# Adding two biases inside the products, copying out on ScalarE, and a re-planned order in a fused residual block kernel

## Chip, core and metric

The kernel runs on one core of one Trainium2 chip. The metric is device time in microseconds (us) of one execution. Where a time is counted from the start, it is from the first instruction of the profiled execution.

## What is computed

Four residual blocks follow one another on x, 4 batches of 256 tokens with 128 features: a hyperbolic attention block with its feed-forward part (L0), a mixture of experts with eight experts of which two are taken for each token (L1), a product with a projection of the condition (L2), and a causal attention with one additional image token (L3). The change touches L3 alone; its core is

```python
B, S, _ = word_hidden_states.shape
qkv = word_hidden_states @ c_attn_w + c_attn_b
q_word, k_word, v_word = jnp.split(qkv, 3, axis=-1)
img = image_hidden_states[:, None, :]
k_img = img @ uk_w.T + uk_b
v_img = img @ uv_w.T + uv_b
...
scores = jnp.einsum('bhqd,bhkd->bhqk', q, k) / jnp.sqrt(jnp.float32(HDIM))
scores = jnp.where(causal[None, None], scores, jnp.float32(MASK_OUT))
...
attn = jax.nn.softmax(scores, axis=-1)
out = jnp.einsum('bhqk,bhkd->bhqd', attn, v)
out = out.transpose(0, 2, 1, 3).reshape(B, S, EMBED)
out = out @ c_proj_w + c_proj_b
```

There are 16 heads of 8 features. The biases c_attn_b (384 numbers) and c_proj_b (128) are random, not zero.

## The kernel before

Tokens lie on the 128 partitions in T = 8 tiles; batch b has tiles 2b and 2b + 1, and half h of the tokens (batches 2h and 2h + 1) has four. All data stay in SBUF. The work is cut into named stages, each with the batch or half it works on, and ORDER (line 72) is one list of them. Every engine's program walks this list and does its own part of each stage, in that order, so the list sets the queue of every engine at once. SyncE does the loads at the start, the rows of maxima (maxT) and the stores (out).

PSUM has eight banks. Four form a ring: each use takes the bank whose last use lies furthest back in ORDER, TensorE waits until that use was emptied, and the engine that empties it signals. The other four are two pairs, for the scores T of the first attention, the maxima M and the scores U of the second.

The stages that matter here, with their engines:

- vectors (TensorE L751, VectorE L1169 and L1170) turns the condition and small vectors; adacols makes columns of the modulation; norm, atanh, variance, center (VectorE; roots on GpSimd, called POOL, L472; logarithms on ScalarE) normalize; features (TensorE L812, ScalarE L601) turn the tokens into features; qkv and qkvsquares, qkvsums, heads, heads2, parts1, parts2 and stacks form exact bf16 three-way splits of Q and K.
- T b g (TensorE L873, ScalarE L651) are scores and exponentials of four heads, Tvalues (TensorE L895, VectorE L1353) their products with V, Tdone the turned result (TensorE L909, VectorE L1374).
- result, vsquares, mobius, tanh, share, sum are the Moebius addition: mobius asks POOL for a root (L519), tanh runs on ScalarE (L683), share scales on ScalarE (L689), sum adds on VectorE (L1465). gu, usum2, f2norm and f2 are the feed-forward part.
- w12a and w12b merge feed-forward weights; w12b's last reader of the raw weights wf1 and w12 is TensorE, and VectorE empties its bank (L1195). consts (POOL L414) makes constants of the gates. utt (TensorE L1000 to L1006, ScalarE L705 to L709) makes the L2 vector: a product, a gelu, a product, a copy, products, a copy. img b (TensorE L1061, VectorE L1572) makes keys and values of the image token.
- logits, router, router2, shared, rw1, gateT, gate, downs, down are the experts, x3 (TensorE L1056, ScalarE L725) the L2 addition.
- qkv3 h (TensorE L833) makes Q, K and V of L3, and VectorE adds the biases while it copies them out of PSUM (L1579, L1581). image (POOL L479) multiplies with the image key. M b g (TensorE L1080 to L1087, VectorE L1594) are the row maxima, maxparts splits them (VectorE L1609 to L1621), maxT sends them as rows through SyncE. U b g, Uvalues, Udone repeat the attention with the causal mask on POOL (L512). outT turns the result, out (TensorE L1110 and L1113) multiplies with the output weights onto x, and VectorE adds the bias while it copies out (L1632). SyncE stores.

POOL's program is in the order of its list too: a root that VectorE asks for is answered when all POOL work listed ahead of it is done. ScalarE loads a table (L542) where the next function is not in the loaded one.

## Time and profile before

| what | us |
|---|---|
| time of the kernel before, median of 3 runs | 256.49 |
| its runs | 254.38, 256.65, 256.49 |
| the profiled execution | 254.75 |
| span of the profiled execution, first to last instruction | 253.0 |
| TensorE, products busy | 192.9 |
| VectorE busy | 183.1 |
| ScalarE busy | 151.5 |
| POOL busy | 80.8 |

The profiled execution took 1.75 us more than its span, for what lies before the first and after the last instruction. TensorE's busy time counts modelled ends of pipelined products, so a busy TensorE is not one at its peak. The program is a long dependent chain with several engines near full in turn, so shares over the whole span say little; stretches have to be read one by one.

### The profile page before, as it was taken

The numbers are of one execution on the slowest core, as the hardware profiler recorded it, in microseconds if no ns is written. First come the engines' busy times: TensorE is split into PE (matmuls) and PEld (weight loads), VectorE is DVE, ScalarE is ACT, GpSimd is POOL, SyncE is SP. The second block draws the span as 40 slices with busy tenths as digits, with TensorE's granted clock in tenths as the row PEclk, the third lists the DMA queues.
The fourth block names the chain that finished last, engine by engine and source line by source line (L and its number), as shares of the span: only waits on it lengthen the run. The fifth ranks groups of instructions, "written<-read, shape, count | busy, mean of one in ns | idle before, by whom it ended". The sixth has DMA issues, their size and how long they took to land.

```text
span 253.0 us, 4843 instructions
## 1 busy us (share of the span) xinstructions
PE 192.9 (76%) x1681; PEld 117.1 (46%) x1681; DVE 183.1 (72%) x629; ACT 151.5 (60%) x299; POOL 80.8 (32%) x127
## 2 busy tenths in 40 slices
...
PEclk9999999999999855655556999999999999999999
...
GB/s 202 139 260 89 0 3 1 3 3 0 3 1 3 0 0 1 1 1 3 0 0 1 0 0 3 0 1 3 0 0 6 0 8 0 3 25 5 5 1 65
DMA packets 8684, 5.29 MB, mean 21 GB/s; under 512 B 1774, under 2 KB 8276, under 8 KB 8660
## 3 DMA queue, kind: packets, MB, share of 16 engines
...
q10 hardware_dynamic: 76, 0.02, 0.0%
...
## 4 chain that ended last, share of the span: by engine, by line
PE 36%; DVE 34%; ACT 13%; issue 7%; POOL 6%; DMA 1%; DVEq 0%; ACTq 0%
ACT PT L651 7%; DVE mword L1594 7%; PE PS L895 4%; PE PS L1048 3%; PE PS L850 3%; PE PS L909 2%; PE PS L833 2%; POOL root_y L472 2%; PE PS L812 2%; ACT stackT L640 2%; PE PS L1087 2%; PE PS L873 1%; DMA x<-in_x 1%; DVE u L1411 1%; PE PS L987 1%
## 5 line engine op out<-in xcount | busy, mean ns | idle before, releaser
L651 ACT ACTIVATE PT<-PS 128x1024 f32<-128x1024 f32 (+1 forms) x64 | 55.2, 925 | 1.3 <-PE PS L873 1.2
L895 PE MATMUL PS<-PT,V 128*32 128x256 f32 (+1 forms) x512 | 30.8, 358 | 5.6 <-POOL PT L512 2.9
L472 POOL TENSOR_TENSOR root_y<-root_s,minus_half 128x4 f32<-128x4 f32 (+1 forms) x14 | 15.9, 1136 | 47.9 <-DVE root_s L1148 36.7
L1594 DVE TENSOR_REDUCE mword<-PS 128x6 f32<-128x768 f32 x32 | 28.9, 948 | 2.3 <-PE PS L1087 2.3
L512 POOL TENSOR_SCALAR_AFFINE_SELECT PT<-PT 128x512 f32<-128x512 f32 x32 | 20.8, 655 | 20.3 <-ACT PT L651 19.5
L873 PE MATMUL PS<-stackT 48*128 48x256 bf16 (+2 forms) x256 | 21.1, 260 | 6.9 <-ACT PT L651 4.3
L451 POOL TENSOR_TENSOR raw<-QK,stack 128x256 f32<-128x256 f32 x16 | 11.3, 714 | 33.4 <-ACT stack L626 30.1
L895 PEld LDWEIGHTS PS<-PT,V 128*32 128x32 f32 x512 | 13.6, 109 | 17.5 <-POOL PT L512 5.2
L873 PEld LDWEIGHTS PS<-stackT 48*128 48x128 bf16 (+1 forms) x256 | 8.2, 94 | 22.0 <-ACT PT L651 11.9
L850 PE MATMUL PS<-ident,stack 128*128 128x128 bf16 x256 | 15.7, 219 | 1.6 <-POOL stack L462 1.6
L519 POOL TENSOR_TENSOR root_y<-root_s,minus_half 128x8 f32<-128x8 f32 x4 | 6.6, 1643 | 32.3 <-DVE root_s L1424 32.3
L640 ACT ACTIVATE stackT<-PS 128x1024 bf16<-128x1024 bf16 x16 | 15.6, 1038 | 1.3 <-PE PS L850 1.3
L850 PEld LDWEIGHTS PS<-ident,stack 128*128 128x128 bf16 x256 | 14.4, 98 | 3.9 <-POOL stack L462 2.9
L987 PE MATMUL PS<-uT,wT 128*128 128x512 f32 x32 | 15.5, 631 | 0.5 <-DVE stackT L1558 0.4
L659 ACT ACTIVATE OT<-PS 128x256 f32<-128x256 f32 x16 | 6.2, 390 | 15.3 <-PE PS L895 15.2
L542 ACT ACT_TABLE_LOAD x10 | 12.8, 1283 | 3.5 <-issue 3.3
L462 POOL TENSOR_TENSOR stack<-raw,stack 128x256 bf16<-128x256 f32 x16 | 11.1, 710 | 6.5 <-ACT stack L633 4.4
L1087 PE MATMUL PS<-later,ident 128*128 128x256 bf16 x64 | 12.5, 278 | 0.0
L953 PE MATMUL PS<-ones,stackT 128*128 128x1 f32 x16 | 3.7, 353 | 11.0 <-DVE stackT L1472 11.0
L1080 PE MATMUL PS<-stackT 51*128 51x256 bf16 x64 | 9.0, 280 | 3.7 <-DVE mword L1594 2.5
L725 ACT ACTIVATE uT<-PS,tcol 128x256 f32<-128x256 f32 x4 | 1.7, 471 | 16.6 <-PE PS L1056 16.6
L1348 DVE COPY stackT<-PS 128x1024 bf16<-128x1024 bf16 x16 | 10.4, 683 | 0.6 <-PE PS L850 0.5
...
## 6 DMA issues: line engine op xcount, KB each, us to landing
...
```

The source lines that it names most:

```text
L451: c.do(g.tensor_tensor(resid[:, i, tiles(b), :].rearrange("p t (h d) -> p (t h) d", d=HD), QK[:, i, tiles(b), :].rearrange("p t (h d) -> p ...
L472: c.do(g.tensor_tensor(roots(root_y, h), roots(root_s, h), minus_half[:, 0:n], ALU.pow), s["root_answered"])
L512: c.do(g.affine_select(out=blocks, in_=blocks, compare_op=ALU.is_ge, fill=0.0, base=0, pattern=[[0, 2], [0, 2], [1, P]], channel_multiplie ...
L542: a.preload_act_table_set(sets[0])
L640: c.do(a.activation(stackT[:, b // HB, 1, :, n0:n0 + P], rbank16(P, *use).rearrange("p (c n) -> p c n", c=CH), ACT.Copy), ring.emptied_by( ...
L651: c.do(a.activation(PT[:, i % NPT, :, 0:width], pbanks(name, b, gr, j)[:, :, 0:width], ACT.Exp, scale=INV_SQRT_HD), pair.emptied_by(name, ...
L850: m = t_.transpose(rbank16(P, *use)[:, ch * P:ch * P + P], stack[:, i, RT * (b % HB) + r, 2 * ch:2 * ch + 2, :].rearrange("p h k -> p (h k ...
L873: m = t_.matmul(pbanks(name, b, gr, j)[:, e, kc * S:kc * S + S - q0], stackT[r, b // HB, 1, ch, q + kc * P:q + kc * P + P], stackT[r, b // ...
L895: m = t_.matmul(PS[32 * j:32 * j + 32, RING + ring.place(*use), q0:S], V[:, RT * b + kc, 4 * gr + j, :], PT[:, i % NPT, j % 2, kc * S:kc * ...
L987: ring.filled(t_.matmul(rbank(*use), w, uT[:, HN * h:HN * h + HN], start=True, stop=True), *use)
L1087: m = t_.matmul(out[:, e, 0:4 * P].rearrange("p (k n) -> p k n", k=2)[:, :, 0:P], ident16[:], bc(later16[:], 1, 2), start=False, stop=True ...
L1594: c.do(v.tensor_reduce(mword[:, b, :, 2 * ch:2 * ch + 2].rearrange("p k e -> p e k"), src[:, :, 0:3 * P].rearrange("p e (k n) -> p e k n", ...
```

## The change

The biases of qkv3 and out no longer come in while VectorE copies out of PSUM. POOL makes, in a new stage bias3, 96 rows of which three are in use (0, 32 and 64): the three bf16 parts of the four bias vectors laid end to end (rows3, 512 columns), and a selector pick3 with ones in the same three rows. One more bf16 product per tile, pick3 turned against rows3, adds the whole bias to each token's row in PSUM. ScalarE then copies Q, K, V and the output out; VectorE has no part in qkv3 and out any more. bias3 uses the raw weights' place as scratch and so waits for w12b. ORDER is new from end to end.

```diff
@@ ORDER @@
-pads; norm 0 2; atanh 0 2; vectors; variance 0 2; adacols; center 0 2; clip 0 0; clip2 0 0; features 0 0; features 0 1; features 0 2;
-features 0 3; usum 0; qkv 0; qkvsquares 0; usum 1; clip 0 1; qkvsums 0; heads 0; qkv 1; heads2 0; weights 0; clip2 0 1; weights 1;
...
-result 0; vsquares 0 0; result 1; w12b; Tvalues 2 3; vsquares 0 1; mobius 0 0; T 3 1; tanh 0 0; Tvalues 3 0; T 3 2; Tdone 2; Tvalues 3 1;
-share 0 0; sum 0 0; norm 1 0; T 3 3; img 0; Tvalues 3 2; Tvalues 3 3; atanh 1 0; Tdone 3; out_squares 1; heads_out 1; utt; variance 1 0;
-center 1 0; heads_out2 1; resultT 2; resultT 3; features 1 0; consts; heads_out3 1; features 1 1; result 2; result 3; vsquares 0 2;
...
-gate 0; tanh 1 1; share 1 1; down 0; x3 0; sum 1 1; x1T 2; x1T 3; logits 1; router 1; qkv3 0; parts1 1 0; router2 1 0; parts1 1 1;
-router2 1 1; router2 1 2; parts2 1 0; router2 1 3; shared 1; router2 1 4; router2 1 5; router2 1 6; router2 1 7; router2 1 8; parts2 1 1;
-rw1 1; router2 1 9; router2 1 10; router2 1 11; stacks 1 0; router2 1 12; router2 1 13; router2 1 14; router2 1 15; stacks 1 1; M 0 0;
-M 0 1; router2 1 16; M 0 2; gateT 1; M 0 3; gate 1; image 0; M 1 0; maxparts 0 0; maxparts 0 1; maxparts 0 2; maxparts 0 3; maxparts 0 4;
-maxparts 0 5; maxparts 0 6; downs 1; down 1; M 1 1; maxT 0; x3 1; M 1 2; eimg 0; qkv3 1; parts1 1 2; U 0 0; parts2 1 2; img 2; M 1 3;
...
-maxparts 3 6; Uvalues 2 2; U 3 0; Uvalues 2 3; U 3 1; Uvalues 3 0; U 3 2; Uvalues 3 1; U 3 3; outT 1; Udone 2; Uvalues 3 2; Uvalues 3 3;
-eimg 3; outT 2; Udone 3; out 1; out 2; outT 3; out 3
+norm 0 2; vectors; pads; atanh 0 2; adacols; variance 0 2; center 0 2; features 0 0; features 0 1; features 0 2; usum 0; clip 0 0;
+clip2 0 0; qkv 0; qkvsquares 0; qkvsums 0; heads 0; weights 0; weights 1; ada 0; weights 2; weights 3; heads2 0; parts1 0 0; features 0 3;
...
+heads_out3 0; result 0; vsquares 0 0; result 1; vsquares 0 1; mobius 0 0; Tvalues 2 3; w12b; bias3; Tvalues 3 0; Tdone 2; tanh 0 0; T 3 1;
+share 0 0; sum 0 0; norm 1 0; T 3 2; Tvalues 3 1; T 3 3; atanh 1 0; Tvalues 3 2; Tvalues 3 3; Tdone 3; out_squares 1; variance 1 0;
+heads_out 1; center 1 0; features 1 0; heads_out2 1; heads_out3 1; resultT 2; resultT 3; result 2; features 1 1; vsquares 0 2; result 3;
+vsquares 0 3; mobius 0 1; img 0; img 1; gu 0; img 2; utt; tanh 0 1; share 0 1; sum 0 1; norm 1 1; atanh 1 1; clip 1 0; clip2 1 0;
...
+usum2 1; tanh 1 0; gu 1; clip 1 1; share 1 0; sum 1 0; clip2 1 1; f2norm 1; f2norm2 1; f2 2; x1T 0; x1T 1; router 0; f2 3; router2 0 0;
+logits 0; shared 0; router2 0 1; router2 0 2; router2 0 3; router2 0 4; router2 0 5; router2 0 6; router2 0 7; vsquares 1 2; rw1 0;
...
+gateT 0; vsquares 1 3; mobius 1 1; gate 0; tanh 1 1; share 1 1; down 0; sum 1 1; x3 0; x1T 2; x1T 3; router 1; logits 1; router2 1 0;
+router2 1 1; router2 1 2; shared 1; router2 1 3; router2 1 4; qkv3 0; router2 1 5; router2 1 6; rw1 1; router2 1 7; parts1 1 0;
+router2 1 8; router2 1 9; router2 1 10; parts1 1 1; router2 1 11; router2 1 12; router2 1 13; router2 1 14; router2 1 15; router2 1 16;
+gateT 1; gate 1; parts2 1 0; parts2 1 1; downs 1; down 1; stacks 1 0; stacks 1 1; M 0 0; x3 1; M 0 1; M 0 2; M 0 3; M 1 0; image 0;
+maxparts 0 0; maxparts 0 1; maxparts 0 2; maxparts 0 3; maxparts 0 4; maxparts 0 5; qkv3 1; parts1 1 2; maxT 0; parts1 1 3; M 1 1; M 1 2;
+img 3; parts2 1 2; U 0 0; U 0 1; parts2 1 3; stacks 1 2; M 1 3; maxparts 0 6; maxparts 1 0; image 1; Uvalues 0 0; U 0 2; maxparts 1 1;
...
+maxparts 3 6; Uvalues 2 1; U 2 3; Uvalues 2 2; U 3 0; outT 0; Uvalues 2 3; U 3 1; eimg 2; eimg 3; out 0; Uvalues 3 0; U 3 2; Uvalues 3 1;
+U 3 3; Udone 2; Uvalues 3 2; Uvalues 3 3; outT 1; Udone 3; out 1; outT 2; outT 3; out 2; out 3
@@ POOL @@
+            def bias_rows():
+                src, rest, part = bias[:, O_CA:O_CA + 4 * D], wf1[:], w12[:].rearrange("p c n -> p (c n)").bitcast(BF16)[:, 0:4 * D]
+                pool.wait_ge(ld_bias, LD_BIAS)
+                ring.wait_emptied(pool, "w12b", 0)
+                c.do(g.memset(pick3[:], 0.0))
+                c.do(g.tensor_copy(rows3[:], src))
+                c.settle()
+                for i in range(3):
+                    c.do(g.memset(pick3[32 * i:32 * i + 1, :], 1.0), s["rows3_made"])
+                    c.settle()
+                c.do(g.tensor_tensor(rest, src, rows3[:], ALU.subtract))
+                c.settle()
+                c.do(g.tensor_copy(part, rest))
+                c.settle()
+                c.do(g.tensor_tensor(rest, rest, part, ALU.subtract))
+                c.settle()
+                c.do(g.tensor_copy(rows3[32:64, :], part[32:64, :]), s["rows3_made"])
+                c.settle()
+                c.do(g.tensor_copy(rows3[64:96, :], rest[64:96, :]), s["rows3_made"])
+                c.settle()
@@ ScalarE @@
+            def qkv3(h):
+                for i in range(HT):
+                    t, use = HT * h + i, ("qkv3", h, i)
+                    ring.wait_full(act, *use)
+                    src = rbank(*use)
+                    c.do(a.activation(QK[:, :, t, :], src[:, 0:2 * D].rearrange("p (i d) -> p i d", i=2), ACT.Copy), s["qk_ready1"])
+                    c.do(a.activation(V[:, t, :, 0:HD], src[:, 2 * D:3 * D].rearrange("p (h d) -> p h d", d=HD), ACT.Copy), ring.emptied_by(*use))
+            def out(b):
+                use = ("out", b, 0)
+                ring.wait_full(act, *use)
+                c.do(a.activation(x[:, tiles(b), :], rbank(*use)[:, 0:S].rearrange("p (r d) -> p r d", r=RT), ACT.Copy), ring.emptied_by(*use))
@@ TensorE @@
             def qkv3(h):
                 ring.wait_emptied(pe, "x3", h, 0)
+                if h == 0:
+                    pe.wait_ge(s["rows3_made"], 5)
                 for t in range(HT):
-                    project(uT, wca[:], HT * h + t, "qkv3", h, t)
+                    use, t0 = ("qkv3", h, t), (HT * h + t) * P
+                    ring.wait_to_fill(pe, *use)
+                    o = rbank(*use)[:, 0:3 * D]
+                    t_.matmul(o, uT[:, t0:t0 + P], wca[:], start=True, stop=False)
+                    ring.filled(t_.matmul(o, pick3[0:96, :], rows3[0:96, 0:3 * D], start=False, stop=True), *use)
...
                     t_.matmul(o, uT[:, t0:t0 + P], ident[:], start=True, stop=False)
+                    t_.matmul(o, pick3[0:96, :], rows3[0:96, 3 * D:4 * D], start=False, stop=False)
@@ VectorE: qkv3 (L1574) and out (L1629) removed @@
```

## Rows read from the trace of the kernel before

**Rows 1.** The page: granted clock in 40 slices, in tenths; shares of the chain.
```profile
PEclk9999999999999855655556999999999999999999
...
PE 36%; DVE 34%; ACT 13%; issue 7%; POOL 6%; DMA 1%; DVEq 0%; ACTq 0%
```
**Rows 2.** Stretches: bounds, length; PE, PEld, DVE, ACT, POOL busy (instructions); clock; DMA.
```profile
158.25:172.14 13.89, 13.45 (x88) 7.90 (x90) 12.84 (x50) 11.02 (x16) 7.50 (x12) 1.00 0.00 1
172.14:227.90 55.76, 48.70 (x496) 23.43 (x494) 50.45 (x92) 24.14 (x39) 18.43 (x32) 1.00 0.02 5
227.90:242.28 14.38, 12.44 (x196) 6.97 (x200) 4.93 (x21) 13.91 (x27) 10.79 (x17) 1.00 0.02 4
```
**Rows 3.** Groups by line: operation, count, then busy time and mean ns of one.
```profile
L659 ACT ACTIVATE OT<-PS 128x256 f32<-128x256 f32 x16 | 6.2, 390 | 15.3 <-PE PS L895 15.2
...
L1552 DVE TENSOR_TENSOR stackT<-stackT,PS 128x512 f32<-128x512 f32 x8 | 4.9, 675 | 0.5 <-PE PS L1035 0.5
...
L1579 DVE TENSOR_TENSOR QK<-PS,bias 128x256 f32<-128x256 f32 x8 | 3.3, 418 | 0.4 <-PE PS L833 0.4
...
L479 POOL TENSOR_TENSOR xn<-QK,ada 128x512 f32<-128x512 f32 x2 | 2.5, 1270 | 0.0
...
L1581 DVE TENSOR_TENSOR V<-PS,bias 128x128 f32<-128x128 f32 x8 | 2.2, 279 | 0.0
```
**Rows 4.** Timeline of ScalarE around the first tanh: start, duration; idle before in brackets.
```profile
75.41 1.94 ACT L651 ACTIVATE PT<-PS 128x1024 f32<-128x1024 f32 x2 [0.37 <-PE PS L873]
...
78.66 0.20 ACT L683 ACTIVATE tok<-tok 128x4 f32<-128x4 f32 x1
```
**Rows 5.** Timeline of TensorE: the second half's gates, shared and routed down products.
```profile
178.88 1.03 PE L1035 MATMUL PS<-stackT,spread 24*128 24x512 bf16 x4
...
180.94 1.97 PE L1042 MATMUL PS<-stackT,wT 128*128 128x512 f32 x4
...
182.74 3.60 PE L1048 MATMUL PS<-stackT,wT 128*128 128x512 f32 x8
```
**Rows 6.** Timeline of POOL and VectorE beside each other near 203 us.
```profile
202.40 1.23 POOL L512 TENSOR_SCALAR_AFFINE_SELECT PT<-PT 128x512 f32<-128x512 f32 x2
...
203.11 0.56 DVE L1615 TENSOR_TENSOR mres<-mtok,m 128x32 f32<-128x32 f32 x1
203.71 0.18 DVE L1617 CAST m<-mres 128x32 bf16<-128x32 f32 x1
```
**Rows 7.** Timeline of the front, several engines.
```profile
7.52 0.17 DVE L1226 TENSOR_SCALAR tok<-root_s 128x8 f32<-128x8 f32 x1
...
8.11 0.30 PE L751 MATMUL PS<-ident,rows 38*128 38x38 f32 x1 [8.11 <-DMA rows<-in_mask_Bx1x1xS_ff]
...
9.98 0.43 DVE L1170 COPY condB<-cols 128x512 f32<-128x512 f32 x1
...
35.38 1.94 ACT L651 ACTIVATE PT<-PS 128x1024 f32<-128x1024 f32 x2
```
**Rows 8.** Timeline of VectorE, and of TensorE in utt, from 89 to 100 us.
```profile
89.70 0.69 DVE L1380 TENSOR_REDUCE hs<-xn 128x64 f32<-128x512 f32 x1 [0.78 <-ACT xn L665]
...
93.00 0.16 DVE L1253 TENSOR_TENSOR tok<-tok,root_y 128x4 f32<-128x4 f32 x1 [1.19 <-POOL root_y L472]
...
93.27 1.85 PE L1006 MATMUL PS<-cols,condB 128*128 128x8 f32 x8
...
99.44 0.78 DVE L1415 TENSOR_TENSOR xn<-u,ada 128x256 f32<-128x256 f32 x1
```
**Rows 9.** Timeline of VectorE at the first half's logits.
```profile
134.18 0.19 DVE L1493 TENSOR_TENSOR rt<-PS,router_t 128x32 f32<-128x32 f32 x1 [2.29 <-PE PS L982]
```
**Rows 10.** Timeline of TensorE: begin of out 1 and out 2, begin of outT 3.
```profile
245.50 0.39 PE L1110 MATMUL PS<-ident,uT 128*128 128x128 f32 x2
...
247.29 0.42 PE L812 MATMUL PS<-ident,att 128*128 128x128 f32 x2
```
**Rows 11.** Busy times, as in rows 2, from gu 1 to the rise of the clock.
```profile
121.87:137.80 15.93, 15.93 (x61) 13.81 (x62) 9.55 (x50) 6.39 (x19) 3.65 (x3) 0.50 0.00 0
```

More of the change, by code:

```diff
@@ L81 @@
-share 0 0; sum 0 0; norm 1 0; T 3 3; img 0; Tvalues 3 2; Tvalues 3 3; atanh 1 0; Tdone 3; out_squares 1; heads_out 1; utt; variance 1 0;
-center 1 0; heads_out2 1; resultT 2; resultT 3; features 1 0; consts; heads_out3 1; features 1 1; result 2; result 3; vsquares 0 2;
-vsquares 0 3; usum2 0; mobius 0 1; tanh 0 1; share 0 1; sum 0 1; norm 1 1; atanh 1 1; clip 1 0; gu 0; variance 1 1; clip2 1 0; f2norm 0;
-center 1 1; f2norm2 0; f2 0; f2 1; features 1 2; features 1 3; img 1; vsquares 1 0; vsquares 1 1; mobius 1 0; gu 1; tanh 1 0; share 1 0;
@@ L93 @@
-maxparts 1 0; parts1 1 3; Uvalues 0 0; U 0 1; img 3; parts2 1 3; U 0 2; stacks 1 2; maxparts 1 1; maxparts 1 2; maxparts 1 3; maxparts 1 4;
-maxparts 1 5; Uvalues 0 1; U 0 3; stacks 1 3; maxT 1; M 2 0; M 2 1; image 1; M 2 2; Uvalues 0 2; U 1 0; M 2 3; Uvalues 0 3; U 1 1;
-maxparts 1 6; maxparts 2 0; maxparts 2 1; maxparts 2 2; maxparts 2 3; maxparts 2 4; Uvalues 1 0; maxparts 2 5; M 3 0; Uvalues 1 1; U 1 2;
-Udone 0; U 1 3; M 3 1; outT 0; maxT 2; M 3 2; out 0; M 3 3; Uvalues 1 2; U 2 0; Uvalues 1 3; U 2 1; Uvalues 2 0; U 2 2; maxparts 2 6;
```

46 lines of the change are left out of this document (18 added, 28 removed).

## Prediction

> **What bounds the kernel now.** I read the page first: the digits of the granted clock in its 40 slices [rows 1]. They stand at full speed except from some 82 to 139 us, where they lie near half, the lower of the two levels, 1.2 GHz. Then the chain of work that ended last [rows 1]. No engine owns it: TensorE has 36%, VectorE 34%, ScalarE 13%. So I cut the span where the chain changes hands and took busy times by stretch [rows 2]. From the logits of the second half of the tokens (158.25) to the first maxima of the image attention (172.14, stage M 0 0) TensorE is busy 13.45 of 13.89 us and VectorE 12.84: both are full. From there to the last maxima (227.90) VectorE is busy 50.45 of 55.76 us, so it sets the pace, with 5.3 us idle. From 227.90 to 242.28 ScalarE is busy 13.91 of 14.38: the last eight groups of exponentials. The reader should see that taking work off VectorE pays in the second of these stretches alone, and that work put on TensorE costs in the first, on ScalarE in the third.
>
> **The exchange itself.** VectorE loses eight pairs of additions and four of the output: 8 x (0.418 + 0.279) = 5.6 us, and 4 x 0.42 = 1.7 us priced as the 256-element addition [rows 3]. ScalarE takes the same twelve over. Its 256-element copy out of PSUM takes 0.39 us [rows 3], one of 128 not more, not less than the 0.2 us of its smallest operation [rows 4]; I take 0.3. The four tiles of half 1 (2.8 us) are hidden if ScalarE is free at the time: now it is busy 24.14 of 55.76 us in that stretch [rows 2]. Were it not, they cost 2.8.
>
> TensorE gets 16 more bf16 products. No row shows one of 384 columns. Below, nothing, if it slips in beside the next weights; above, the 1.03 us that four bf16 products of 512 columns with 24 rows span make 0.26 each [rows 5]. I take 0.17, since it has three quarters of those columns, and 0.1 for the short ones. Four before M 0 0 lie on a full TensorE: 0.7 us. Their new wait for the bias rows costs nothing: POOL has made them some 70 us earlier, and with that cover gone TensorE would stand for the 5.5 us of the next paragraph.
>
> POOL gets the ten operations of bias3. Two subtractions at 1.27 us, the row of 128x512 with two inputs [rows 3], and four copies between 0.62, a one-input pass over as much (1.23 for two [rows 6]), and 1.27; I take 0.62, the row with as few inputs. With an estimated 0.5 for the four fills that is 5.5 us, or 8.1 at most. It begins after w12b, behind the root of mobius 0 0, and the next on POOL is the root of norm 1 0, some 7.5 us later by the order now. So the engine's own time costs nothing in the middle case; at 8.1 us norm's root waits 0.6.
>
> **Its neighbours on VectorE.** In [rows 6] VectorE's subtraction of 32 elements takes 0.56 us while a POOL pass runs, and ends as that pass ends; an operation of that size that meets a gap takes 0.18. So a POOL pass that reads SBUF holds VectorE's small operations back until it is over. bias3 runs while VectorE does tanh, share, sum and norm of the first Moebius sum, a chain of some 22 such operations. Below, nothing, if the passes fall on waits; above, all six reading passes, 2 x 1.27 + 4 x 0.62 = 5.0 us. I take 1.5, about a third, as part of bias3 falls on VectorE's PSUM reads and its wait for TensorE. The Trainium skill (SBUF — State Buffer, Who interferes with whom) states the same as a lock: a VectorE operation with two SBUF inputs, or a copy, cast or tensor_scalar in a two-port mode, excludes a GpSimd operation that reads SBUF, and whoever comes first keeps the port for its whole instruction. By that alone the sum would be up to 3.5 us higher.
>
> **The new order, stage by stage** (the sum's other terms; each a walk of the queues with durations of rows).
>
> 1. Front, +1.0. VectorE now does vectors before atanh 0 2. TensorE has the vectors only at 8.11 + 0.30; atanh began at 7.52 without them [rows 7]. Two copies later (0.43 the longer [rows 7]) it can begin at 9.2, 1.7 late. Of that the copies, 0.7 with their gaps, no longer stand between atanh and variance, so variance begins about 0.8 to 1.0 late; I take 0.8. The rest of the front trades features 0 3 against an earlier qkv 0. T 0 0's exponentials, at 35.38 [rows 7], come 0.8 later with one pair of squares (1.0) still to do, of which ScalarE's waits in the T stages give back 0.8. Bounds 0 and 1.8.
>
> 2. tanh 0 0, +1.5. ScalarE did T 3 1 (75.41) and then tanh (78.66) [rows 4]. Now tanh is queued ahead of T 3 1, and tanh's input comes after POOL's root, w12b and Tdone 2 on VectorE, so ScalarE waits some 2.5 us with T 3 1, share, T 3 2 and T 3 3 behind it. Of the 2.5, waits that ScalarE has there now give back 1.0: T 3 3 starts 1.5 later. Bounds 0 and 2.5.
>
> 3. From T 3 3 to tanh 0 1, -2.1. variance 1 0 now fills VectorE's wait for the squares (0.78), center no longer waits for its root (1.19), and with consts gone from POOL the product that took 0.78 us should take the 0.42 of its like [rows 3, 8]: 2.3. utt no longer holds TensorE and ScalarE ahead of resultT, with 1.85 us of products at the lower clock [rows 8]; by the walk 1.2 more, so -3.5. But utt now stands ahead of tanh 0 1 on ScalarE, behind img 0, img 1, gu 0 and img 2 on TensorE. That gives back at most its 1.85, at least the 0.7 by which it is late even at the upper clock; I take 1.4.
>
> 4. To the gates of half 0, -0.8. VectorE waits 2.29 us for logits 0 [rows 9]. f2 2, by estimate 2.2 us, now fills that wait, and the logits themselves come 1.4 later behind f2's products.
>
> 5. logits 1 to the last maxima, +2.2. The order used to run the gates and the down product of half 1 inside M 0 and M 1, under VectorE's reductions. Now they stand before stacks 1 0 on TensorE: 1.03 + 1.97 + 3.60 = 6.6 us [rows 5], the bias products 0.7, and by estimate 1.2 for the transposed gates and two waits for banks: M 0 0 comes 8.5 later after logits 1. In return VectorE, the bound after M 0 0, has 6.3 us less: four gates at 0.675, qkv3 1 2.8, img 2 and out 0 0.4 each [rows 3]. This holds if its waits stay at 5.3 us; there are as many products of U between the maxima, and each waits for ScalarE to empty a pair of banks.
>
> 6. Tail, +1.6. outT 0 and out 0 move among the last groups of exponentials, on the ScalarE that sets the pace: 2 x 0.35. After outT 3 TensorE now does out 2 before out 3, where it had done it earlier: 0.9 us, as out 1 and out 2 took 1.79, from 245.50 to 247.29 [rows 10].
>
> The sum: +1.0 + 1.5 + 1.5 - 2.1 - 0.8 + 2.2 + 1.6 = +4.9 us. The profiled execution took 254.75, 253.0 of it the span: 259.6. It is one of the faster ones, 1.7 under the median; the forecast stays with the sum, 1.2% over the median. This measurement can tell about 1% from no change.
>
> **Rivals.**
> Faster: TensorE is not the bound before M 0 0. If the gate and down products of half 1 (6.6) slip under VectorE's own work there, M 0 0 comes 1.9 later and not 8.5, and the sum falls to 253.0. For it: VectorE is nearly as full there. Against it: stacks 1 0 follows those products in TensorE's queue. It decides from 5.7 us hidden on; M 0 0 then starts under 17 us after logits 1.
>
> No change: the chain resynchronizes. Between 121.87 and 137.80 TensorE is busy all 15.93 us at the lower clock [rows 11]; delays of the front and of tanh 0 0 (4.0 with the port) that end there cost nothing if its queue is full anyway: 255.6. Against it: that stretch begins when VectorE frees a bank, so a delay arrives.
>
> Slower still: the port at its bound, +3.5: 263.1. For it, [rows 6]; against it, half of bias3 meets PSUM reads. This is the lock of the Trainium skill's page SBUF — State Buffer taken at its word.
>
> The clock: if img and gu, now packed into 100 to 105, keep TensorE at 2.4 GHz further on, up to half of the 15.93 us goes [rows 11], say 6: 253.6. Against it: after them TensorE idles until center 1 1, as it did before the clock stayed low.
>
> **How the numbers follow.** Forecast 259.6 as the sum goes, 45%, of which a third ends within 1% of 256.49 (253.9 to 259.1) as its small terms vary by 3 us. TensorE not the bound, 23%; no change, 12%; the port, 13%; the clock, 7%. Faster: 20 of 23 and 5 of 7, so 0.25. Within 1%: 15 + 3 + 12, so 0.30. Slower: 30 + 13, and 2 of the clock where it gives little, so 0.45. The range takes in the faster rival less 2 us of DVE waits and the port's bound: 251.0 to 264.0; the forecast's own range is 256.5 to 262.5.
>
> **What would show it.** In the new profile: variance 0 2 near 11.3; ScalarE idle 2 us or more before its tanh near 79; VectorE's small operations of 0.5 us and more beside bias3; the tanh after utt near 106; M 0 0 some 22 us after logits 1, and then 49 to 50 us to the last maxima; 26 to 27 us from there to the end. It is wrong if M 0 0 comes early, if the stretch after it keeps 55 us, or if the clock's low slices shrink.

## The result, and the profile after

The changed kernel takes 262.35 us, the median of 259.26, 261.73, 262.96 and 263.25; the kernel before, run beside it, 256.57 (254.38 to 257.31). The ratio is 1.0225 with an interval of 1.0158 to 1.0293: slower by more than 1%. The profiled execution took 259.26, 257.2 of it the span, 4.2 more than the span before. One thing has to be known to read it: its mean granted clock is 0.92, that of the other three 0.889 to 0.895, and their spans are 259.6 to 261.1. The kernel before, run again beside the experiments, mostly has 254.6 to 255.0 at 0.893. Between executions of about equal clock the change costs some 5 us (259.6 at 0.895 against 254.6 to 255.0 at 0.893); the profiled pair shows 4.2. The ratios here and below compare only executions within 1.5% of the fastest of their kernel, so a ratio can differ from that of the medians.

The stages' times, read from the engines' timelines of the two profiled executions, in the stretches of the prediction's terms:

| reached (each stretch runs from the line above) | before, at us | after, at us | change of the stretch | forecast |
|---|---|---|---|---|
| resultT 0 copied (ScalarE), front and T stages | 69.65 | 74.39 | +4.7 | +1.0 |
| last exponentials of T 3 3 | 84.53 | 92.21 | +2.9 | +3.0 |
| tanh 0 1 | 105.90 | 111.10 | -2.5 | -2.1 |
| logits 1 begins on TensorE | 157.00 | 160.36 | -1.8 | -0.8 |
| end of the last maxima | 227.99 | 231.09 | -0.3 | +2.2 |
| end of the span | 253.0 | 257.2 | +1.1 | +1.6 |
| sum | | | +4.2 | +4.9 |

The total came close by luck: a loss of 3.7 us in the first line that was not forecast was set off by 3.5 in the fourth and the fifth. Nor do all lines show the order alone, as the lower clock level lies at other places in the two executions. In the first line it has 3.4 us after and none before, in the second 6.1 and none, in the third 7.6 after and 15.9 before, in the fourth 23.9 after and 31.8 before.

Page of the changed kernel: its clock digits and the chain, against [rows 1].

```profile
PEclk9999999997999677785558999999999999999999
...
DVE 35%; PE 35%; ACT 15%; issue 6%; POOL 5%; DMA 2%; POOLq 0%; DVEq 0%; ACTq 0%
```

From 84 to 141 us the low slices are shallower than before, and a new one stands at 58 to 64 us, in the T stages; the shares of the chain hardly moved. No engine became the bound of the whole.

Front, timelines of VectorE and POOL of the changed kernel (start, us, engine, line, operation, idle time before):

```profile
7.74 1.65 POOL L474 TENSOR_TENSOR root_y<-root_s,minus_half 128x8 f32<-128x8 f32 x1 [5.66 <-DVE root_s L1192]
...
8.88 0.37 DVE L1274 SCALAR_TENSOR_TENSOR tok<-tok,root_s 128x8 f32<-128x8 f32 x2
9.28 1.92 DVE L1275 TENSOR_SCALAR tok<-tok 128x8 f32<-128x8 f32 x1
11.23 0.17 DVE L1277 TENSOR_TENSOR tok<-root_s,root_y 128x8 f32<-128x8 f32 x1
...
9.37 1.80 POOL L414 MEMSET stack<- 128x2048 bf16 x1
13.49 1.64 POOL L474 TENSOR_TENSOR root_y<-root_s,minus_half 128x8 f32<-128x8 f32 x1 [2.32 <-DVE root_s L1194]
```

An operation of eight elements takes 1.92 us, and ends as POOL's fill of the pads ends. The stage pads used to lie first in the list; now it follows vectors, and so the fill falls into atanh 0 2. The root of variance 0 2 starts 1.8 late. Beside POOL's root at 7.74, which also reads SBUF, VectorE's operations of eight elements keep their 0.17 to 0.18 us (two in 0.37 at 8.88): not every POOL operation holds them back.

T stages, timelines of ScalarE and TensorE of the changed kernel:

```profile
60.81 1.02 ACT L664 ACTIVATE stackT<-PS 128x1024 bf16<-128x1024 bf16 x1 [1.60 <-PE PS L887]
62.47 2.85 ACT L664 ACTIVATE stackT<-PS 128x1024 bf16<-128x1024 bf16 x3 [0.64 <-PE PS L887]
...
58.88 5.34 PE L887 MATMUL PS<-ident,stack 128*128 128x128 bf16 x64 [1.09 <-POOL stack L464]
```

The stacks of batches 2 and 3 now stand back to back: 64 products in one go, after a wait for POOL's parts. ScalarE, which sets the pace here, waits 2.24 us for them. But the clock has a part in it, as a window over these products shows (columns as in [rows 2]; the clock is the 0.50):

```profile
58.84:62.26 3.42, 3.38 (x32) 3.38 (x33) 2.03 (x5) 1.39 (x2) 2.62 (x9) 0.50 0.02 5
```

What each costs is told apart by e3 and e4 below.

Beside bias3, timelines of POOL, VectorE and ScalarE of the changed kernel:

```profile
83.45 1.15 POOL L519 TENSOR_TENSOR wf<-bias,rows 128x512 f32<-128x512 f32 x1
84.67 0.63 POOL L521 CAST w<-wf 128x512 bf16<-128x512 f32 x1
85.37 1.18 POOL L523 TENSOR_TENSOR wf<-wf,w 128x512 f32<-128x512 f32 x1
...
83.46 1.16 DVE L1483 TENSOR_TENSOR tok<-tok,root_y 128x4 f32<-128x4 f32 x1
84.73 0.57 DVE L1492 TENSOR_TENSOR tok<-tok 128x4 f32<-128x4 f32 x1
85.49 1.09 DVE L1499 TENSOR_TENSOR tok<-tok 128x4 f32<-128x4 f32 x1
...
83.15 0.20 ACT L707 ACTIVATE tok<-tok 128x4 f32<-128x4 f32 x1 [1.94 <-DVE tok L1479]
87.30 0.98 ACT L713 ACTIVATE u<-xn,tok 128x128 f32<-128x128 f32 x3 [2.12 <-DVE tok L1502]
```

Three operations of four elements, 0.16 us each elsewhere, take 2.82 together; each ends with a pass of POOL. Share on ScalarE waits 2.12 us behind them.

Before M 0 0, timelines of TensorE, ScalarE and VectorE of the changed kernel:

```profile
168.06 0.33 PE L1110 MATMUL PS<-rows,pick 96*128 96x384 bf16 x1
175.71 3.60 PE L1085 MATMUL PS<-stackT,wT 128*128 128x512 f32 x8
179.15 3.74 PE L887 MATMUL PS<-ident,stack 128*128 128x128 bf16 x64
...
168.43 0.38 ACT L757 ACTIVATE QK<-PS 128x256 f32<-128x256 f32 x1 [0.26 <-PE PS L1110]
168.71 0.27 ACT L758 ACTIVATE V<-PS 128x128 f32<-128x128 f32 x1
...
183.52 1.82 DVE L1628 TENSOR_REDUCE mword<-PS 128x6 f32<-128x768 f32 x2 [0.35 <-PE PS L1130]
```

The stretch from there to the end of the last maxima as one window of the changed kernel (length, busy time of PE, PEld, DVE, ACT and POOL, clock, DMA share, GB/s):

```profile
183.52:231.09 47.57, 40.41 (x460) 19.07 (x457) 40.38 (x75) 25.58 (x46) 18.39 (x30) 1.00 0.01 3
```

and the same stretch of the kernel before, to be read beside [rows 2]:

```profile
172.84:227.99 55.15, 47.99 (x488) 23.09 (x486) 50.01 (x92) 23.53 (x38) 18.43 (x32) 1.00 0.02 5
```

The down product and the stacks stand one behind the other ahead of M 0 0, as forecast. After it VectorE has 9.6 us less to do (17 instructions fewer, 7.5 us by their rows, and others that take less time), and waits 7.2 us instead of 5.1.

### The profile page after: what moved, and what is told of

Read it like the earlier page. It is cut to its first block, busy times and chain, and to the rows that moved or that the text cites. A ratio compares the mean times of both kernels' runs of the same rounds, so it can differ in the third digit from the quotient of the medians.

```text
span 257.2 us, 4886 instructions
## 1 busy us (share of the span) xinstructions
PE 194.1 (75%) x1697; PEld 116.0 (45%) x1697; DVE 179.6 (70%) x609; ACT 156.7 (61%) x319; POOL 85.3 (33%) x137
## 4 chain that ended last, share of the span: by engine, by line
DVE 35%; PE 35%; ACT 15%; issue 6%; POOL 5%; DMA 2%; POOLq 0%; DVEq 0%; ACTq 0%
DVE mword L1628 8%; ACT PT L675 6%; PE PS L887 5%; PE PS L932 4%; PE PS L1085 3%; PE PS L1024 3%; POOL root_y L474 3%; PE PS L1109 2%; PE PS L910 2%; PE PS L870 2%; DMA x<-in_x 2%; POOL stack L464 1%; DVE u L1455 1%; PE PS L1130 1%; PE PS L946 1%
## 5 line engine op out<-in xcount | busy, mean ns | idle before, releaser
L932 PE MATMUL PS<-PT,V 128*32 128x256 f32 (+1 forms) x512 | 31.9, 370 | 0.7 <-POOL PT L536 0.6
L474 POOL TENSOR_TENSOR root_y<-root_s,minus_half 128x4 f32<-128x4 f32 (+1 forms) x14 | 15.9, 1135 | 48.7 <-DVE root_s L1192 36.4
L910 PE MATMUL PS<-stackT 48*128 48x256 bf16 (+2 forms) x256 | 22.0, 264 | 11.8 <-ACT PT L675 9.2
L536 POOL TENSOR_SCALAR_AFFINE_SELECT PT<-PT 128x512 f32<-128x512 f32 x32 | 20.5, 644 | 16.7 <-ACT PT L675 15.9
L887 PE MATMUL PS<-ident,stack 128*128 128x128 bf16 x256 | 17.4, 231 | 3.4 <-POOL stack L464 1.3
L849 PE MATMUL PS<-ident,xn 128*128 128x128 f32 x16 | 4.8, 424 | 19.0 <-ACT xn L613 11.6
L887 PEld LDWEIGHTS PS<-ident,stack 128*128 128x128 bf16 x256 | 16.0, 104 | 6.1 <-POOL stack L464 2.9
L1024 PE MATMUL PS<-uT,wT 128*128 128x512 f32 x32 | 14.8, 603 | 0.0
L849 PEld LDWEIGHTS PS<-ident,xn 128*128 128x128 f32 x16 | 2.4, 198 | 20.6 <-ACT xn L613 12.6
```

Of the source, the lines that this page charges most:

```text
L474: c.do(g.tensor_tensor(roots(root_y, h), roots(root_s, h), minus_half[:, 0:n], ALU.pow), s["root_answered"])
L536: c.do(g.affine_select(out=blocks, in_=blocks, compare_op=ALU.is_ge, fill=0.0, base=0, pattern=[[0, 2], [0, 2], [1, P]], channel_multiplie ...
L887: m = t_.transpose(rbank16(P, *use)[:, ch * P:ch * P + P], stack[:, i, RT * (b % HB) + r, 2 * ch:2 * ch + 2, :].rearrange("p h k -> p (h k ...
L910: m = t_.matmul(pbanks(name, b, gr, j)[:, e, kc * S:kc * S + S - q0], stackT[r, b // HB, 1, ch, q + kc * P:q + kc * P + P], stackT[r, b // ...
L932: m = t_.matmul(PS[32 * j:32 * j + 32, RING + ring.place(*use), q0:S], V[:, RT * b + kc, 4 * gr + j, :], PT[:, i % NPT, j % 2, kc * S:kc * ...
L1024: ring.filled(t_.matmul(rbank(*use), w, uT[:, HN * h:HN * h + HN], start=True, stop=True), *use)
```

## Experiments

One table for all profiled executions: span and mean granted clock, and four distances in us: from T 0 0's first exponentials to the copy of resultT 0, from tanh 0 0 to share 0 0 (both on ScalarE), from tanh 0 1 to logits 1, and from M 0 0's first reduction to the end of the last.

| kernel | median us | ratio to before | span, clock | T stages | tanh to share | tanh 0 1 to logits 1 | maxima |
|---|---|---|---|---|---|---|---|
| before | 256.57 | | 253.0, 0.906 | 34.27 | 2.78 | 51.10 | 55.15 |
| changed | 262.35 | 1.0225 (1.0158 to 1.0293) | 257.2, 0.92 | 37.16 | 4.15 | 49.26 | 47.57 |
| e1 order alone | 265.10 | 1.0281 (1.0231 to 1.0330) | 263.7, 0.877 | 35.58 | 1.92 | 52.22 | 53.01 |
| e2 exchange alone | 262.17 | 1.0215 (1.0173 to 1.0256) | 260.8, 0.876 | 34.27 | 4.77 | 51.08 | 59.09 |
| e3 pads first | 260.25 | 1.0095 (1.0051 to 1.0139) | 259.8, 0.895 | 35.60 | 4.15 | 52.46 | 48.94 |
| e4 T unbunched | 259.35 | 1.0058 (1.0017 to 1.0099) | 261.9, 0.875 | 34.91 | 4.12 | 52.34 | 49.32 |
| e5 old front | 258.94 | 1.0084 (1.0009 to 1.0159) | 253.6, 0.919 | 35.77 | 4.12 | 49.22 | 47.56 |
| e6 bias3 early | 257.96 | 1.0106 (1.0056 to 1.0155) | 255.5, 0.919 | 37.73 | 1.92 | 49.22 | 47.57 |
| e7 combined | 260.96 | 1.0197 (1.0136 to 1.0258) | 260.0, 0.888 | 37.74 | 1.54 | 50.88 | 47.57 |
| e8 eimg later | 262.23 | 1.0239 (1.0173 to 1.0306) | 261.6, 0.883 | 34.28 | 4.76 | 51.61 | 59.45 |
| e9 bias3 late | 258.54 | 1.0084 (1.0034 to 1.0135) | 256.4, 0.906 | 35.58 | 1.91 | 50.82 | 47.57 |
| e10 old front, bias3 late | 256.21 | 0.9907 (0.9857 to 0.9956) | 256.7, 0.887 | 35.86 | 1.92 | 52.45 | 48.91 |
| e11 the same, T 3 1 first | 257.60 | 1.0005 (0.9943 to 1.0066) | 255.4, 0.893 | 35.15 | 2.79 | 49.25 | 49.46 |
| e12 exchange, bias3 late | 266.69 | | 267.2, 0.872 | 35.78 | 2.79 | 51.55 | 60.48 |

The ratios go by the kernel before as it ran beside each group, on another chip each: medians of 256.54 for e1 to e4, 255.35 for e5 to e8 and 256.38 for e9 to e12.

### Order and exchange apart

e1 has the new list with VectorE adding the biases, e2 the old list with the exchange:

```diff
-mobius 0 0; Tvalues 2 3; w12b; bias3; Tvalues 3 0; Tdone 2; tanh 0 0
+mobius 0 0; Tvalues 2 3; w12b; Tvalues 3 0; Tdone 2; tanh 0 0
```
```diff
-vsquares 0 1; mobius 0 0; T 3 1; tanh 0 0
+vsquares 0 1; mobius 0 0; bias3; T 3 1; tanh 0 0
```

> The new order alone, without bias3: VectorE adds the biases and copies out as before. Theory (the order costs, the exchange about pays for itself): against the changed kernel the bias passes on POOL no longer hold VectorE's small operations back (three of them 2.3 us longer beside bias3), TensorE has 0.65 us of bias products less ahead of M 0 0, ScalarE 0.8 less in the tail; VectorE has qkv3 1 (2.8) and out 0 (0.4) back in the stretch of the maxima. Sum -0.5: about 262 us against 262.35, so 5 over the kernel before; T 3 0 near 74.9 us, share 0 0 near 85, the stretch from M 0 0 to the last maxima near 50.5. Rival (the exchange is what costs): 256 to 258, as the kernel before.

> The old order with the exchange: bias3 listed right behind mobius 0 0 (the same place in POOL's queue as in the changed kernel), bias products on TensorE, copies on ScalarE. Theory (the order costs): POOL's passes hold VectorE back by 1.5 to 2.3 us near 78 to 84 us, four bias products cost up to 0.65 us ahead of M 0 0, VectorE loses 3.2 us between M 0 0 and the last maxima, and ScalarE has 0.8 more in the tail: -0.5 to +0.5, so 256 to 257 us, not more than 1% from the kernel before; maxima stretch 52 us against 55.1. Rival (the exchange is what costs): 260 us or more.

Each alone is about as slow as both together, or slower: the 256 to 257 us expected of e2 was missed by 5, the 262 of e1 by 3. The order alone has 261.6 at a clock of 0.889 and 259.9 at 0.895, the changed kernel 260.9 and 259.6: the new order costs all of it, and in it the exchange about pays for itself, as the theory had it. In the old order the exchange does not. Timelines of VectorE and ScalarE of e2 show why it gains nothing there:

```profile
196.67 0.68 DVE L1378 CAST stack<-QK 128x768 bf16<-128x768 f32 x1 [0.81 <-ACT QK L757]
200.58 0.85 DVE L1385 CAST stack<-raw 128x512 bf16<-128x512 f32 x1 [3.22 <-POOL raw L453]
...
195.59 0.23 ACT L768 ACTIVATE eimg<-mres 128x32 f32<-128x32 f32 x1
195.73 0.37 ACT L757 ACTIVATE QK<-PS 128x256 f32<-128x256 f32 x1
196.26 0.38 ACT L757 ACTIVATE QK<-PS 128x256 f32<-128x256 f32 x1
197.07 0.38 ACT L757 ACTIVATE QK<-PS 128x256 f32<-128x256 f32 x1 [0.26 <-PE PS L1110]
197.88 0.39 ACT L757 ACTIVATE QK<-PS 128x256 f32<-128x256 f32 x1 [0.26 <-PE PS L1110]
```

VectorE, free of qkv3 1, stands for 4 us until the parts of that same Q and K come back. Is it the table load and eimg 0 ahead of the copies? e8 moves eimg 0 behind them:

```diff
-x3 1; M 1 2; eimg 0; qkv3 1; parts1 1 2; U 0 0; parts2 1 2; img 2; M 1 3; maxparts 1 0; parts1 1 3
+x3 1; M 1 2; qkv3 1; parts1 1 2; U 0 0; parts2 1 2; img 2; M 1 3; maxparts 1 0; parts1 1 3; eimg 0
```

> The old order with the exchange, as in the run of the exchange alone, with eimg 0 moved from ahead of qkv3 1 to behind parts1 1 3. Theory (ScalarE's queue is what the exchange costs in the old order): the copies of qkv3 1 no longer stand behind a table load of 1.28 us and eimg 0, VectorE's waits of 0.81 and 3.22 us at 196 to 200 shrink by 1.5 or more, and the time falls by 1.5 to 260.6 against 262.17. Rival (the loss there is the clock's, which fell to the lower level between 214 and 222 in that run): no gain, 262.

```profile
195.82 0.38 ACT L757 ACTIVATE QK<-PS 128x256 f32<-128x256 f32 x1 [1.17 <-PE PS L1110]
...
200.94 0.43 DVE L1385 CAST stack<-raw 128x512 bf16<-128x512 f32 x1 [3.33 <-POOL raw L453]
```

In these lines of e8's ScalarE and VectorE the first copy now waits 1.17 us for TensorE, and VectorE's wait is 3.33. ScalarE's queue was not the cause: the copies follow TensorE's tiles of qkv3 1, 0.81 us apart, and those follow x3 1. Part of e2's 59.09 us is likely the clock, which between 210 and 225 averaged 0.66, with 10.2 us at its lower level. e3 and e10 lose 1.4 and 1.3 us of their stretch to 3.4 us at that level (48.94 and 48.91 against 47.57), so by estimate 3 to 4 us go to it here, and about 55 is left, as in the kernel before. No run tests that.

### The front and the T stages

e3 moves one stage; e4 undoes the bunching.

```diff
-norm 0 2; vectors; pads; atanh 0 2
+pads; norm 0 2; vectors; atanh 0 2
```
```diff
-parts1 0 2; parts1 0 3; Tvalues 1 0; T 1 2; Tvalues 1 1; parts2 0 2; parts2 0 3; Tdone 0; T 1 3; Tvalues 1 2; stacks 0 2; stacks 0 3
-masks; Tvalues 1 3; T 2 0; Tdone 1; out_squares 0; T 2 1; heads_out 0; Tvalues 2 0; heads_out2 0; T 2 2
+parts1 0 2; Tvalues 1 0; T 1 2; parts2 0 2; Tvalues 1 1; T 1 3; parts1 0 3; Tdone 0; stacks 0 2; masks; Tvalues 1 2; T 2 0
+parts2 0 3; Tvalues 1 3; T 2 1; Tdone 1; out_squares 0; Tvalues 2 0; T 2 2; heads_out 0; stacks 0 3; heads_out2 0; heads_out3 0
```

> The changed kernel with the stage pads back at the head of the order, one stage moved. Theory: POOL's fill of the pads, 1.80 us at 9.37, is what VectorE's operation of 8 elements at 9.28 stands behind for 1.92 us. With the fill at 2 us that operation takes 0.17, the root of variance 0 2 starts at 11.7 instead of 13.5, and the exponentials of T 0 0 at 35.4 to 36.0 instead of 37.2; if nothing in the T stages gives it back, 260.6 against 262.35. Rival (vectors ahead of atanh is the delay, as the prediction had it): the root at 12.6 or later and no more than 0.5 us gained. Rival (the T stages take it up): the root early, T 3 0 still at 74.5 or later.

> The changed kernel with parts1, parts2 and stacks of batches 2 and 3 apart from each other again, as in the old order, and heads_out3 0 ahead of resultT 0; all else as in the changed kernel. Theory: ScalarE's waits of 1.60 and 0.64 us for the two stacks that now stand back to back (60.81 and 62.47) go, and T 3 0's exponentials start at 73.2 instead of 74.9, 37.7 us after T 0 0's becoming 36; 260.6 against 262.35. Rival (ScalarE is full there anyway, one pair of squares more is the whole of it): T 3 0 stays 37.5 us or more behind T 0 0, no gain.

Timelines of VectorE and POOL of e3, and of ScalarE of e4:

```profile
9.90 0.17 DVE L1275 TENSOR_SCALAR tok<-tok 128x8 f32<-128x8 f32 x1
...
2.09 1.79 POOL L414 MEMSET stack<- 128x2048 bf16 x1
12.37 1.65 POOL L474 TENSOR_TENSOR root_y<-root_s,minus_half 128x8 f32<-128x8 f32 x1 [3.13 <-DVE root_s L1194]
```
```profile
59.77 1.94 ACT L664 ACTIVATE stackT<-PS 128x1024 bf16<-128x1024 bf16 x2 [0.29 <-PE PS L887]
```

With the fill out of the way the operation takes 0.17, and the root starts 1.1 earlier. What is left, 12.37 against 11.70, is vectors ahead of atanh: 0.7, and 0.8 was forecast. Unbunched, the wait for the stack is 0.29 and the T stages take 34.91 us. The 37.16 of the changed kernel's execution are not the measure for that. e3 has the same bunched stacks with the clock at 1.00 throughout these stages, and in this line of its ScalarE waits 0.79 us for them and not 2.24:

```profile
58.91 3.77 ACT L664 ACTIVATE stackT<-PS 128x1024 bf16<-128x1024 bf16 x4 [0.79 <-PE PS L887]
```

The T stages take 35.60 there and 35.58 in e1 and e9. So the bunching costs 0.7 us, and the other 1.6 came with 3.4 us at the lower clock level. That level is not the bunching's doing alone: e5, e10 and e12 have 3.4 us of it in these stages too, with the old list there, and take 35.77 to 35.86 where the kernel before, e2 and e8 take 34.27 at the full level. At equal clock e3 gains 1.3 us (spans of 255.9 at 0.919 and 258.2 at 0.894, against 257.2 at 0.92 and 259.6 at 0.895); e4's spans at one clock lie too far apart for a figure (255.5 to 257.2 at 0.913 and 0.914), its ratio fell to 1.0058. e5 takes the whole old list up to T 3 0:

```diff
-norm 0 2; vectors; pads; atanh 0 2; adacols; variance 0 2; center 0 2; features 0 0
+pads; norm 0 2; atanh 0 2; vectors; variance 0 2; adacols; center 0 2; clip 0 0
...
-qkv 1; usum 1; parts2 0 0; clip 0 1; consts; qkvsquares 1
+weights 3; qkv 2; qkvsquares 1; ada 0; parts2 0 0; consts; qkv 3
...
-T 3 0; heads_out3 0; result 0
+T 3 0; result 0
```

> The changed kernel with the order of the kernel before up to T 3 0 (consts put in behind parts2 0 0), and its own order from there on. Theory: the fill of the pads, vectors ahead of atanh and the bunched stacks together are the 4.7 us by which T 3 0 comes late in the changed kernel, and nothing later gives them back: T 3 0 at 70.2 to 70.8 us, 257.6 us against 262.35. Rival (a delay of the front is absorbed by the full TensorE stretch behind it): 260 or more.

resultT 0 comes at 70.96, 3.4 earlier than in the changed kernel, and the span is 253.6 at a clock of 0.919 against 257.2 at 0.92: 3.6 less. The delay of the front goes through to the end in full; nothing behind absorbs it. Both executions have 3.4 us at the lower level in their T stages, so the 3.4 are the list's: 2.0 up to T 0 0 and 1.4 in the T stages. Some of the 2.0 is spread, as T 0 0 starts at 35.1 to 36.7 in the nine executions with the old front and at 37.0 to 38.0 in the four with the new one. The median, 258.94, stayed over the 257.6 expected.

### bias3 and VectorE's small operations

e9 moves bias3 in the changed kernel, and e10 does the same in the one with the old front, as does e6 to another place. e9 and e10:

```diff
-Tvalues 2 3; w12b; bias3; Tvalues 3 0
+Tvalues 2 3; w12b; Tvalues 3 0
...
-sum 1 1; x3 0
+sum 1 1; bias3; x3 0
...
+                pool.wait_ge(s["x_new1"], T)
```

and e6:

```diff
-T 1 3; parts1 0 3
+T 1 3; w12b; parts1 0 3
...
-parts2 0 3; Tvalues 1 3
+parts2 0 3; bias3; Tvalues 1 3
...
-Tvalues 2 3; w12b; bias3; Tvalues 3 0
+Tvalues 2 3; Tvalues 3 0
```

> The same, with w12b moved up to behind T 1 3 and bias3 to behind parts2 0 3, into the T stages, where POOL idles 5.4 us and ScalarE sets the pace. Theory (the port): the time from tanh 0 0 to share 0 0 goes from about 4.1 back to 2 us, and the passes of bias3 cost nothing where they now stand: 2 us under the kernel with the old front, 255.6. Rival (the delay beside bias3 comes from the order of tanh and T 3 1, not from the port): same time as the old front. Rival (VectorE or the root of heads_out2 0 waits for bias3 in the T stages): T 3 0 1 to 2 us later, no gain.

> The changed kernel with bias3 alone moved: from behind w12b to behind sum 1 1, where it waits for that sum's last result, so that it runs while VectorE waits for the router of half 1 (3.2 us idle at 158.5). Theory (POOL's passes hold VectorE's small operations back beside tanh 0 0): tanh 0 0 to share 0 0 goes from 4.15 to 1.9 us and 2.2 us come through to the end: 260.1 against 262.35; the new place costs nothing, as TensorE is full and VectorE is not between logits 1 and M 0 0 (19.39 and 14.15 of 20.10 us). Rival (T 3 1 between tanh and share is what keeps share late): 4 us between them still, no gain. Rival (the passes hold back router2 1 instead): M 0 0 up to 2 us later after logits 1, no gain.

> The kernel with the old front and T stages, and bias3 moved as in the run before. Theory: 2.2 us under the old front's 258.9, so 256.7, level with the kernel before (255.4 to 256.6); T 3 0's neighbour resultT 0 at 70 to 71 us, share 0 0 2 us behind tanh 0 0. Rival (no gain beyond the old front): 258.9.

VectorE and ScalarE of e9 at the old place of bias3, POOL and VectorE at the new one:

```profile
81.79 0.16 DVE L1484 TENSOR_TENSOR tok<-tok,root_y 128x4 f32<-128x4 f32 x1
82.41 0.16 DVE L1500 TENSOR_TENSOR tok<-tok 128x4 f32<-128x4 f32 x1
83.44 1.27 ACT L714 ACTIVATE u<-xn,tok 128x128 f32<-128x128 f32 x4
...
161.48 1.15 POOL L524 TENSOR_TENSOR wf<-wf,w 128x512 f32<-128x512 f32 x1
161.86 0.80 DVE L1548 TENSOR_SCALAR rt<-rt 128x32 f32<-128x32 f32 x1 [0.43 <-ACT rt L719]
```

The same operations take 0.16, share no longer waits, and tanh to share is 1.91 instead of 4.15. At the new place one operation is held for 0.6 us, on an engine that is not the bound there. e9's span at 0.919 is 254.6, the changed kernel's at 0.92 257.2. The step in the chain, 2.2 us, is the port's cost, and it comes again in the other lists (e5 to e10: 4.12 to 1.92; e2 to e12: 4.77 to 2.79). e6 shows that the place matters, not the idle time of POOL. VectorE and ScalarE of e6:

```profile
67.54 1.02 DVE L1185 TENSOR_SCALAR rs_s<-hs 128x64 f32<-128x64 f32 x1
69.80 0.71 DVE L1206 TENSOR_TENSOR rs_l<-rs_y 128x64 f32<-128x64 f32 x1
...
59.13 1.02 ACT L664 ACTIVATE stackT<-PS 128x1024 bf16<-128x1024 bf16 x1 [2.00 <-PE PS L887]
```

In the T stages bias3 holds back the small operations of heads_out2, and w12b's products ahead of the stacks let ScalarE wait 2.00. The T stages take 37.73 us at the full clock, 3.5 more than the 34.27 of the old list there at that clock, and the gain is gone: 257.96 where 255.6 was expected.

e10 is the best of all: 256.21 in the median where the kernel before has 256.38, and a ratio of 0.9907 between the executions compared. But those ran at a granted clock of 0.911 to 0.925, which the kernel before never reached; at 0.893 and 0.894 e10 has spans of 255.4 and 257.7, the kernel before 254.6 to 255.0. It undoes the loss; a gain over the kernel before is not settled. The higher clock may itself come from the list: no execution of the kernel before, e2, e8 or e12, with the old list behind T 3 0, reached 0.91, and some of each kernel with the exchange and the new list there did. No run tests that, and a comparison at equal clock would take such a gain out.

e12 does the same to the old list with the exchange:

```diff
-mobius 0 0; bias3; T 3 1; tanh 0 0
+mobius 0 0; T 3 1; tanh 0 0
...
-sum 1 1; x1T 2
+sum 1 1; bias3; x1T 2
```

> The old order with the exchange, bias3 moved behind sum 1 1 as in the other runs. Theory (in the old order the exchange costs about 2 us through the port, 1.1 through four bias products on a full TensorE ahead of M 0 0, and gains nothing where VectorE no longer adds the biases, as VectorE then waits for the products of qkv3 1): 2 us under the exchange alone, 260.1 against 262.17; the products, copies and casts of qkv3 1 still leave VectorE idle for about 4 us near 195. Rival (the old order needs no more than bias3 out of the way): 256.

It missed: the median of 266.69 lies 6.6 us over the theory, the fastest execution, 261.55, 1.5. Tanh to share is 2.79 again, as before, but TensorE now waits for the rows, in this line of its timeline:

```profile
165.00 1.03 PE L1110 MATMUL PS<-wca,uT 128*128 128x384 f32 x2 [3.19 <-issue]
```

POOL made them until 164.90. In the old order TensorE does qkv3 0 right behind logits 1, in the new one the products of shared 1 (3.68 us in the changed kernel) stand between; only there is bias3 covered at this place. After that wait the clock averaged 0.71 from 182.5 to 200.

### Tanh ahead of T 3 1

e11 on the list of e10, then e7 on that of e6:

```diff
-result 1; vsquares 0 1; mobius 0 0; Tvalues 2 3; w12b; Tvalues 3 0; Tdone 2; tanh 0 0; T 3 1; share 0 0; sum 0 0; norm 1 0; T 3 2; Tvalues 3 1; T 3 3
+result 1; w12b; Tvalues 2 3; vsquares 0 1; mobius 0 0; T 3 1; tanh 0 0; Tvalues 3 0; T 3 2; Tdone 2; Tvalues 3 1; share 0 0; sum 0 0; norm 1 0; T 3 3
```
```diff
-Tvalues 3 0; Tdone 2; tanh 0 0; T 3 1
+Tvalues 3 0; Tdone 2; T 3 1; tanh 0 0
...
-outT 1; Udone 3; out 1; outT 2; outT 3; out 2; out 3
+outT 1; outT 2; Udone 3; out 1; out 2; outT 3; out 3
```

> The same as the one with bias3 early, with T 3 1 again ahead of tanh 0 0, and at the end outT 2 ahead of Udone 3 and out 2 ahead of outT 3. Theory: tanh first holds the groups T 3 1 to T 3 3 back by about 1 us, and out 2 behind outT 3 costs 0.6 at the end: 254 to 255 us, under the kernel before. Rival (ScalarE's wait moves to the tanh): no gain from the first, 255.6.

> The same with the old order kept up to T 3 3: T 3 1 right behind mobius 0 0 on every engine, ahead of tanh 0 0, and w12b ahead of Tvalues 2 3. Theory (tanh queued ahead of T 3 1 on ScalarE costs 0.6 to 1.0 us, the prediction's second term without the port): the last exponentials of the T stages end at 84.5 to 85.5 us instead of about 86.4, 256 us. Rival (tanh first costs nothing, since share and the sum come earlier for it): same time as the run before or up to 1 us more.

e7 does not test it: T 3 1 still stood behind Tdone 2 in TensorE's queue, so ScalarE waited 3.52 us for its scores. At the end, the swap gave 0.1 us (23.83 to 23.71 from the last maxima to the last copy), not 0.6. In e11 T 3 3 ends 14.88 us after resultT 0 instead of 15.50 in e10, but tanh 0 1 comes 35.68 after it instead of 35.11. The 0.6 us by which T 3 3 is earlier are already gone at atanh 1 0 on ScalarE, which starts 16.96 us after resultT 0 against 16.81 in e10, and waits 0.78 for VectorE. The rest of the later tanh 0 1 may be the clock (17.4 us at the lower level from T 3 3 on, 13.1 in e10). So no cost of tanh first is seen behind T 3 3, and the 256 us expected of e11 became 257.60.

## Why the prediction was right or wrong

The forecast of 259.6 lies on the profiled execution, 259.26, and under the median, which is inside the range. The verdict, slower, was the likeliest case. By its steps:

**The exchange.** The prices held: the bias products take 0.16 us of TensorE's queue each (next product 0.16 to 0.17 after them) where 0.17 was taken, the copies 0.38 and 0.27 against 0.39 and 0.3, bias3 6.1 (81.85 to 87.94) against 5.5; the root of norm 1 0 did not wait.

**Term 1, the front, failed: +1.0 forecast, +4.7 measured in the profiled pair, of which +3.2 is the order's; either is out of its bounds of 0 to 1.8.** Vectors ahead of atanh was right in size (0.7 in e3), though atanh began 0.9 late (8.39 for 7.52) and not 1.7. The step that failed is the one after it, "the rest of the front trades": it passed over pads, a fill that costs nothing where VectorE is idle and 1.1 us beside atanh (e3), and it let ScalarE's waits give back 0.8 in the T stages, which took 1.3 longer at the full clock (35.58 to 35.60 for 34.27), 0.7 of it for the bunched stacks (e4). The last 1.6 came with 3.4 us at the lower clock level, which the profile of before does not have in these stages.

**Term 2 and the port** came to +2.9 for +3.0, by wrong shares. The port was mis-sized: 2.2 instead of 1.5 (e9, e10). Tanh ahead of T 3 1 was given 1.5; to T 3 3 it is some 0.6, and at atanh 1 0 nothing is left (e11). The Trainium skill (SBUF — State Buffer, Who interferes with whom) has the port as a lock held for a whole instruction; the trace agrees in each of the rows beside bias3, 1.16 us for 0.16, but not beside POOL's root at 7.74, where two-input operations kept their time. The prediction's bound of 5.0 was not reached, as part of the passes met waits and reads of PSUM. The page also counts tensor_scalar among the operations that can take both ports, and the 1.92 us of L1275 beside a fill, which reads nothing, agrees with that, though its record begins 0.09 us ahead of the fill's, so the rows do not show which came first. That second place is what the prediction should have looked for: the rule was weighed for bias3 alone.

**Term 3**, -2.1, was -2.5, and the agreement is luck. With the same list there and 14 to 17 us of the stretch at the lower level, as before has 15.9, e1, e4 and e9 take 20.43 to 20.45 us: 0.9 under the 21.37 of before. The rest of the -2.5 goes with the clock, as the changed kernel's profile has 7.6 us at that level. The tanh behind utt stands at 111.10 and not near 106; the terms themselves add up to 107.8 there (105.9 + 1.0 + 3.0 - 2.1).

**Term 4**, -0.8, was -1.8 in this execution, and depends on the clock, not on the step that was worked out. That step did happen, VectorE's wait for logits 0 fell from 2.29 to 0.20 us in this line of the changed kernel:

```profile
140.34 0.19 DVE L1537 TENSOR_TENSOR rt<-PS,router_t 128x32 f32<-128x32 f32 x1 [0.20 <-DVE tok L1461]
```

But tanh 0 1 to logits 1 takes 49.2 us in the changed kernel, e5, e6 and e11, with 24 to 26 us of it at the lower level, 50.8 to 50.9 in e7 and e9 with 31, and 52.2 to 52.5 in e1, e3, e4 and e10 with 34. The kernel before takes 51.10 with 31.8, so at its clock nothing of the gain is left; why the filled wait gives none stays open. The same eight products of the down stage in e1 and in the changed kernel:

```profile
150.70 6.46 PE L1048 MATMUL PS<-stackT,wT 128*128 128x512 f32 x8
```
```profile
153.00 3.70 PE L1085 MATMUL PS<-stackT,wT 128*128 128x512 f32 x8
```

The clock was 0.50 there in e1 (150.5 to 154.5) and 1.00 in the changed kernel. The rival of the clock was thus half right: the low slices did shrink, in the profiled execution alone of the changed kernel's four. There the clock rose at 106.63, after 6.8 us in which TensorE, with gu and img among its work, was busy 5.74, and fell again at 113.46.

**Term 5 was mis-sized: +2.2 forecast, -0.3 measured.** M 0 0 came 7.3 later after logits 1, not 8.5, and its first product 21.2 us after the last of logits 1 (161.61 to 182.82), where 22 was said; the stretch behind it lost 7.6, not 6.3 (55.15 to 47.57; the text said 49 to 50). The list of what VectorE loses left out 1.3 us that move along with gates and down (0.69, 0.40 and 0.18). The condition, "if its waits stay at 5.3", was off by 2.

**Term 6**, +1.6, was +1.1: 1.5 among the last exponentials, 0.8 behind them, and 1.2 less from the last copy to the end (3.4 before, 2.3 after), which was not forecast.

The sum, by estimate, with each line read at the clock of before: +3.2 + 2.8 - 0.9 + 0 - 0.3 + 1.1 = +5.9, close to the 5.8 between the medians and over the 4.9 of the forecast.

**Rivals.** The chain that resynchronizes fell with e5: 3.4 us of the front gave 3.6 at the end. TensorE not the bound before M 0 0 fell with the row at 179.15: 7.3 of 8.5 came through.
